# Five stacked graph layers on one core: one GpSimd add for both tiles of a granule, more of the tails on ScalarE, constants loaded by SyncE, and an interleaved last sweep

## The chip, the cores and the metric

The kernel runs on one core of one Trainium2 chip. The metric is the device time of one execution, in microseconds (us). A core has TensorE (PE), VectorE (DVE), ScalarE (ACT), GpSimd (POOL) and SyncE (SP), each with an instruction queue of its own; they meet only through semaphores.

## The reference

Four graph layers share one 4096x4096 float32 matrix `adj`, and each is followed by a residual sum and a layer normalisation. The features are 4096x128.

```python
def mlp(x, W1, b1, W2, b2, W3, b3):
    a = leaky_relu                         # slope 0.01
    return a(a(a(x @ W1 + b1) @ W2 + b2) @ W3 + b3)

u = x                                      # layer 0: three rounds, returns v
for _ in range(3):
    v = mlp(adj @ u, uv_W1, uv_b1, uv_W2, uv_b2, uv_W3, uv_b3)
    u = mlp(adj @ v, vu_W1, vu_b1, vu_W2, vu_b2, vu_W3, vu_b3)
x = layernorm(x + v)

A = adj + I; d = A.sum(axis=1) ** -0.5     # layer 1
x = layernorm(x + (d[:, None] * A * d[None, :] @ x) @ W.T + b)
e = 1 / sqrt(A.sum(axis=1))                # layer 2
x = layernorm(x + relu((e[:, None] * A * e[None, :]) @ (x @ W2) + b2))
x = layernorm(x + (adj.T @ x) / adj.sum(axis=0)[:, None])   # layer 3
```

## The kernel before

There are eight sweeps over the matrix: four of kind MLP_U, one MLP_LAST, CONV_1, CONV_2 and HYPER. A sweep computes, for each of 8 output blocks `i` of 512 nodes, the sum over 8 input blocks `j`. Tile (i, j) is loaded as one 1 MB transfer into one of five slots of `raw`, and is used in two halves, called granules, of 128x1024. A granule multiplies two 128x512 tiles. There are 368 loads and 1024 uses of granules: sweeps 1 to 6 need only 40 loads each, since a loaded tile also serves the next sweep where its input is known. In those stretches ("doubled") a granule is used twice in a row; at the opening of a sweep each is used once ("single").

A granule is split into float32r parts: ACT copies it to `mat_hi` (five slots), DVE subtracts to get `mat_lo`, and PE does three matmuls for each of two tiles (hi x hi, lo x hi, hi x lo). The features are split likewise into `u_hi` and `u_lo`. A granule in the set NATIVE skips the split: PE multiplies it in fp32 from `raw`, with the unsplit operand (`u_full`, or `x_res` in HYPER). SP loads the next tile into a slot once DVE has made the low half of its last granule, and once GpSimd has added it where it is counted.

128 of the granules of the first four sweeps are "counted": GpSimd adds their two 128x512 tiles into `row_sums` (an add each), and ACT's copy puts column sums into `col_sums`. Behind the fourth sweep PE adds `row_sums` over partitions with 64 matmuls of one column, in thirds behind three tail steps of the last MLP_U tail (31), and DVE and ACT make the degree scales (`row_degrees`, at use ROW_DEGREES). Later `row_sums` holds the layer's operand, under the name `u_full`. `x_res` holds first the transposed x, then the residual.

When the last granule of an output block is used, its *tail* runs: `evacuate` (ACT, or DVE where a part was saved), `leaky1` to `leaky3` with `dense2` and `dense3` or `natural` on PE, then for the normed kinds a sum, `moments` (DVE), `root` (ACT), `norm` and `normalise`, then `operand`, which makes `u_hi` (ACT) and `u_lo` (DVE) for the next sweep. Tails are numbered 0 to 63 in the order of their last use.

The order of all this is written out. `OPENING` gives the first tiles of a sweep as pairs of positions, with `n` for native. `TENSOR_PLACES`, `SCALAR_PLACES` and `VECTOR_PLACES` say, for each kind and for each of 8 tails, how many uses behind its last granule a step stands in that engine's queue. A split of a granule stands behind the use that frees its slot. Queues run in order, so a step that waits holds back the splits behind it.

## Time and profile before

| | |
|---|---|
| median of 3 runs | 1585.0 us (1583.36 to 1591.09) |
| the profiled execution, its own time | 1585.75 us |
| its span in the profile | 1583.8 us |
| mean granted clock of PE | 0.993 |
| busy: PE, DVE, ACT, POOL | 1558.2, 1186.8, 947.5, 521.3 us |
| from HBM | 390.86 MB, 248 GB/s |

Busy time is the time in which at least one instruction of the engine was under way. PE's matmuls overlap in its pipeline, so the distance between their starts says more of its rate. The granted clock is 1.0 for 2.4 GHz and 0.5 for 1.2 GHz.

### The profile page before, as it was taken

How to read it: one execution, taken by the hardware profiler on the slowest of the kernel's cores; microseconds unless marked ns; L12 is line 12 of the kernel's file. 1: busy time of each engine (PE TensorE's matmuls, PEld its weight loads, DVE VectorE, ACT ScalarE, POOL GpSimd, SP SyncE). 2: the span in 40 equal slices, each digit the busy share in tenths (PEclk: the TensorE clock that was granted, in tenths of full speed). 3: DMA queues.
4: the chain of work that ended last, by engine and by line, in shares of the span. 5: the costliest groups of instructions: out<-in, count | busy, mean ns of one | idle time of the engine just before them, and what ended most of it. 6: DMA issues, size and time to landing. Idle time of an engine off the chain costs nothing.

```text
span 1583.8 us, 19202 instructions
## 1 busy us (share of the span) xinstructions
PE 1558.2 (98%) x6822; PEld 1238.7 (78%) x6822; DVE 1186.8 (75%) x1435; ACT 947.5 (60%) x1525; POOL 521.3 (33%) x285
## 2 busy tenths in 40 slices
PE   8999999999999999999999999999999999999997
PEld 6778788788887888877888778886888776867776
DVE  6999975776658856688564787668866678988887
ACT  6865554754557555575554655555555456877775
POOL 0479963179742878428352000001000001000000
PEclk9999999999999999999999999999999999999999
DMA  9875665764557646586455566565756488979995
GB/s 372 332 300 215 262 214 211 265 221 178 205 194 289 214 161 213 189 295 210 174 202 206 210 235 218 200 221 215 281 181 218 175 345 322 370 294 399 360 375 216
DMA packets 57244, 394.19 MB, mean 249 GB/s; under 512 B 6528, under 2 KB 7168, under 8 KB 10176
## 3 DMA queue, kind: packets, MB, share of 16 engines
q1 hardware_dynamic: 55728, 390.42, 66.6%
q0 software_dynamic: 560, 1.84, 0.3%
q8 instruction: 56, 0.92, 0.2%
q10 hardware_dynamic: 864, 0.72, 0.1%
q14 instruction: 36, 0.29, 0.1%
HBM read 390.86 MB, written 2.10 MB: 248 GB/s over the span
## 4 chain that ended last, share of the span: by engine, by line
PE 87%; DVE 6%; POOL 4%; ACT 1%; DMA 1%; issue 1%; ACTq 0%; SPq 0%; POOLq 0%
PE acc L913 17%; PE acc L914 17%; PE acc L915 17%; PE part L915 8%; PE part L914 8%; PE part L913 8%; DVE mat_lo L632 4%; PE acc L909 4%; POOL row_sums L475 4%; PE tail L804 3%; PE tail L814 2%; DMA raw<-stream 1%; PE tail L824 1%; ACT mat_hi L503 1%; PE part L862 0%
## 5 line engine op out<-in xcount | busy, mean ns | idle before, releaser
L632 DVE TENSOR_TENSOR mat_lo<-raw,mat_hi 128x1024 fp32r<-128x1024 f32 x696 | 990.9, 1457 | 353.9 <-ACT mat_hi L503 256.7
L503 ACT ACTIVATE mat_hi<-raw 128x1024 fp32r<-128x1024 f32 x568 | 588.9, 1056 | 327.9 <-PE part L915 205.6
L475 POOL TENSOR_TENSOR row_sums<-row_sums,raw 128x512 f32<-128x512 f32 x256 | 491.0, 1918 | 347.8 <-DMA raw<-stream 323.9
L913 PE MATMUL acc<-mat_hi,u_hi 128*128 128x512 f32 x1392 | 576.2, 414 | 11.6 <-DVE mat_lo L632 9.1
L914 PE MATMUL acc<-mat_lo,u_hi 128*128 128x512 f32 x1392 | 543.9, 391 | 0.0
L915 PE MATMUL acc<-mat_hi,u_lo 128*128 128x512 f32 x1392 | 543.7, 391 | 0.0
L913 PEld LDWEIGHTS acc<-mat_hi,u_hi 128*128 128x128 f32 x1392 | 262.3, 188 | 85.8 <-issue 32.4
L914 PEld LDWEIGHTS acc<-mat_lo,u_hi 128*128 128x128 f32 x1392 | 262.4, 189 | 65.5 <-issue 15.6
L915 PEld LDWEIGHTS acc<-mat_hi,u_lo 128*128 128x128 f32 x1392 | 262.2, 188 | 55.5
L913 PE MATMUL part<-mat_hi,u_hi 128*128 128x512 f32 x576 | 232.0, 403 | 0.0
L507 ACT ACTIVATE mat_hi<-raw 128x512 fp32r<-128x512 f32 x256 | 159.3, 624 | 113.3 <-PE part L915 102.8
L915 PE MATMUL part<-mat_hi,u_lo 128*128 128x512 f32 x576 | 225.4, 391 | 0.0
L914 PE MATMUL part<-mat_lo,u_hi 128*128 128x512 f32 x576 | 225.3, 391 | 0.0
L469 POOL TENSOR_TENSOR raw<-raw,ident 128x512 f32<-128x512 f32 x16 | 22.6, 1413 | 472.6 <-DMA raw<-stream 472.6
L913 PEld LDWEIGHTS part<-mat_hi,u_hi 128*128 128x128 f32 x576 | 108.9, 189 | 25.5 <-issue 3.6
L914 PEld LDWEIGHTS part<-mat_lo,u_hi 128*128 128x128 f32 x576 | 108.8, 189 | 25.5 <-issue 3.6
L915 PEld LDWEIGHTS part<-mat_hi,u_lo 128*128 128x128 f32 x576 | 108.8, 189 | 22.8
L489 POOL DMA_DIRECT2D out_blocks<-sum_n x7 | 3.9, 564 | 235.8 <-ACT sum_n L572 235.8
L804 PE MATMUL tail<-out_t,w 128*128 128x512 f32 x144 | 73.1, 592 | 0.6 <-ACT out_t L548 0.6
L548 ACT ACTIVATE out_t<-tail,b_mlp 128x512 f32<-128x512 f32 x72 | 48.3, 675 | 8.1 <-PE tail L804 8.0
L548 ACT ACTIVATE out_t<-out_t,b_mlp 128x512 f32<-128x512 f32 x24 | 17.4, 724 | 59.6 <-DVE out_t L650 59.6
L507 ACT ACTIVATION_READ_ACCUMULATOR mat_hi<-raw 128x1 f32 x256 | 47.8, 187 | 0.0
(82 smaller groups left out, 663.9 us busy)
## 6 DMA issues: line engine op xcount, KB each, us to landing
raw<-stream SPq DMA_DIRECT2D x367, 1024.0 KB, 5.4
x_res<-stream SPq DMA_DIRECT2D x16, 256.0 KB, 6.3
out_blocks<-sum_n POOLq DMA_DIRECT2D x7, 256.0 KB, 6.0
raw<-stream SPq DMA_DIRECT2D x2, 512.0 KB, 6.0
w<-weights ACTq DMA_DIRECT2D x1, 448.0 KB, 8.9
out_blocks<-sum_n SPq DMA_DIRECT2D x1, 256.0 KB, 2.0
...
```

Of the source, the lines that this page charges most:

```text
L469: nc.gpsimd.tensor_tensor(diagonal_squares(load), diagonal_squares(load), over_tiles(ident[:]), ALU.add).then_inc(diagonal_added, 1)
L475: nc.gpsimd.tensor_tensor(row_sums[:, here], row_sums[:, here], raw_of(g)[:, t * BLOCK:(t + 1) * BLOCK], ALU.add).then_inc(row_added, 1)
L503: nc.scalar.activation(mat_hi[:, split_slot(g), :], raw_of(g), ACT.Copy).then_inc(hi_done, 1)
L507: done = nc.scalar.activation(mat_hi[:, split_slot(g), t * BLOCK:(t + 1) * BLOCK], raw_of(g)[:, t * BLOCK:(t + 1) * BLOCK], ACT.Copy, accu ...
L548: nc.scalar.activation(out_t[n % 2][:], source[:], ACT.Prelu, bias=b_mlp[:, bias:bias + 1], alpha=LEAK).then_inc(act_ready[k], 1)
L632: nc.vector.tensor_tensor(mat_lo[:, split_slot(g), :], raw_of(g), mat_hi[:, split_slot(g), :].bitcast(f32), ALU.subtract).then_inc(lo_done, 1)
L804: nc.tensor.matmul(where[:], w[:, (tail.sweep % 2) * 3 + k, :], out_t[n % 2][:], start=True, stop=True).then_inc(dense_done[k - 1], 1)
L814: done = nc.tensor.matmul(where[:, tile(c)], out_t[n % 2][:, tile(c)], w[:, layer, :], start=True, stop=True)
L909: done = nc.tensor.matmul(target[:], full[:, tile(jt)], raw_of(use.granule)[:, strip], start=start, stop=stop)
L913: nc.tensor.matmul(target[:], high[:, tile(jt)], hi, start=start, stop=False)
L914: nc.tensor.matmul(target[:], high[:, tile(jt)], lo, start=False, stop=False)
L915: done = nc.tensor.matmul(target[:], low[:, tile(jt)], hi, start=False, stop=stop)
```

## The change

1. GpSimd. `row_sums` and `x_res` become the two rows of one tile `sums`. A counted granule takes one add of 128x2x512: the first tile goes to `row_sums`, the second to `x_res`. `x_res` is cleared ahead of the first counted granule, once the transposed x has been used. After the last counted granule of a block of columns the second row is added to the first. The residual's loads wait for all of it.
2. Tails. ACT takes over `leaky3` of MLP_LAST (as `leaky_n`), `scale` and `normalise` of CONV_1 and `normalise` of MLP_LAST. DVE then also computes `shift` in these.
3. Constants. Six transfers move from ACT's queue at the start to SP's queue, one ahead of each of loads 7 to 12.
4. Order. New openings and places for all kinds. CONV_1 has five native tiles in place of three. HYPER gets an opening that interleaves three output blocks, so that input blocks 6 and 7 come late.

```diff
-TAILS_BEFORE_SCALED = BLOCKS * KINDS.index(CONV_2)
+TAILS_BEFORE_SCALED = BLOCKS * KINDS.index(CONV_1)
-SCALAR_SCALES = (CONV_2, HYPER)
+CONSTANTS_FROM = 7
+SCALAR_SCALES = (CONV_1, CONV_2, HYPER)
...
-    MLP_LAST: "33 00 01 11 10 45 54 55 23 32",
-    CONV_1: "10n 00 01 11 33 44 54n 32 55n 45 23",
-    HYPER: "",
+    MLP_LAST: "00 33 01 10 45 11 32 23 44 54 55",
+    CONV_1: "10n 33 00n 01 11 32 45 54 44n 22 55n 23n",
+    HYPER: "12 24 21 01 10 00 22 23 13 11 25 04 26 27 15 06 20 16 07 05 17 14 02",
...
-        return [v for i in outs for j in inputs for v in single(sweep, i, j)]
+        first = [(outs[int(a)], inputs[int(b)]) for a, b in OPENING[HYPER].split()]
+        rest = [(i, j) for i in outs for j in inputs if (i, j) not in first]
+        return [v for i, j in first + rest for v in single(sweep, i, j)]
...
+LAST_COUNTED = [max(g for g in COUNTED if LOADS[g // HALVES].i == i) for i in range(BLOCKS)]
 def adds_before(g):
-    return GRANULE_TILES * sum(c < g for c in COUNTED)
+    return sum(c < g for c in COUNTED) + sum(c < g for c in LAST_COUNTED)
...
-ROW_DEGREES = DEGREE_TAIL.done + 9
+ROW_DEGREES = DEGREE_TAIL.done + 10
...
-        x_res = sb("x_res", [P, NODES])
-        row_sums = sb("row_sums", [P, NODES])
+        sums = sb("sums", [P, HALVES, NODES])
+        row_sums, x_res = sums[:, 0, :], sums[:, 1, :]
...
-                        sp.wait_ge(x_natural, BLOCKS)
+                        sp.wait_ge(row_added, adds_before(GRANULES) + 2)
...
+                if CONSTANTS_FROM <= n < CONSTANTS_FROM + 6:
+                    load_constant(n - CONSTANTS_FROM)
...
-                    for t in range(GRANULE_TILES):
-                        pool.wait_ge(row_added, adds_before(g) + t + 1)
-                        nc.gpsimd.tensor_tensor(row_sums[:, here], row_sums[:, here],
-                                                raw_of(g)[:, t * BLOCK:(t + 1) * BLOCK],
+                    if g == COUNTED[0]:
+                        pool.wait_ge(x_natural, BLOCKS)
+                        nc.gpsimd.memset(x_res, 0.0).then_inc(row_added, 1)
+                    pool.wait_ge(row_added, adds_before(g) + 2)
+                    tiles = raw_of(g).rearrange("p (t n) -> p t n", t=GRANULE_TILES)
+                    nc.gpsimd.tensor_tensor(sums[:, :, here], sums[:, :, here], tiles, ALU.add).then_inc(row_added, 1)
+                    if g in LAST_COUNTED:
+                        pool.wait_ge(row_added, adds_before(g) + 3)
+                        nc.gpsimd.tensor_tensor(row_sums[:, here], row_sums[:, here], x_res[:, here],
                                                 ALU.add).then_inc(row_added, 1)
...
+                elif step == "leaky_n":
+                    act.wait_ge(zero_set, 1)
+                    act.wait_ge(natural_taken, n - FIRST_NORMED + 1)
+                    nc.scalar.activation(sum_n[n % 2][:], sum_n[n % 2][:], ACT.Prelu,
+                                         bias=zero[:], alpha=LEAK).then_inc(act_n_ready, 1)
...
-                if t == -1:
-                    load_constants()
```

What the tables of places do is seen in the queues. First DVE, from the end of the fourth sweep into the MLP_LAST opening: `mat_lo` is a low half, `out_t<-acc,partial` an evacuation, `degree` and `degree_inv` belong to the row degrees, `sum_n` to `var_eps` is the block of a tail from bias to moments. Before:

```order
L632 TENSOR_TENSOR mat_lo<-raw,mat_hi 128x1024 x7
L743 TENSOR_TENSOR u_lo<-tail,u_hi 128x512
L759 TENSOR_SCALAR degree<-part 128x32
...
L773 TENSOR_TENSOR conv_scale<-degree_inv,not_zero 128x32
L632 TENSOR_TENSOR mat_lo<-raw,mat_hi 128x1024
L650 TENSOR_TENSOR out_t<-acc,partial 128x512
L632 TENSOR_TENSOR mat_lo<-raw,mat_hi 128x1024 x4
L650 TENSOR_TENSOR out_t<-acc,partial 128x512
L632 TENSOR_TENSOR mat_lo<-raw,mat_hi 128x1024 x3
L656 TENSOR_TENSOR sum_n<-tail,b_rows 128x512
L661 SCALAR_TENSOR_TENSOR sum_n<-sum_n 128x512
L667 TENSOR_TENSOR sum_n<-sum_n,x_res 128x512
```

And now:

```order
L650 TENSOR_TENSOR mat_lo<-raw,mat_hi 128x1024 x3
L668 TENSOR_TENSOR out_t<-acc,partial 128x512
L755 TENSOR_SCALAR degree<-part 128x32
...
L769 TENSOR_TENSOR conv_scale<-degree_inv,not_zero 128x32
L650 TENSOR_TENSOR mat_lo<-raw,mat_hi 128x1024 x6
L668 TENSOR_TENSOR out_t<-acc,partial 128x512
L650 TENSOR_TENSOR mat_lo<-raw,mat_hi 128x1024 x2
L674 TENSOR_TENSOR sum_n<-tail,b_rows 128x512
L681 TENSOR_TENSOR sum_n<-sum_n,sums 128x512
L707 BN_STATS stats<-sum_n 128x6 x4
```

The row degrees now stand behind the evacuation of tail 32, and the leaky between bias and residual is gone from this queue. Behind that, up to the low half of the last single granule but one, come 2, 3 and 1 more low halves, with norm and the block of tail 33 between them; before, it was 4, 1 and 1.

Second ACT, the same place in the program, now:

```order
L526 ACTIVATE mat_hi<-raw 128x1024 x2
L568 ACTIVATE out_t<-out_t,b_mlp 128x512
L630 ACT_TABLE_LOAD
L630 ACTIVATE degree_root<-degree_safe 128x32
L526 ACTIVATE mat_hi<-raw 128x1024 x3
L568 ACTIVATE out_t<-tail,b_mlp 128x512
L526 ACTIVATE mat_hi<-raw 128x1024 x3
L568 ACTIVATE out_t<-out_t,b_mlp 128x512
L526 ACTIVATE mat_hi<-raw 128x1024 x2
L550 ACTIVATE sum_n<-sum_n,zero 128x512
```

The table load comes behind leaky1 of tail 32 (L568), and L550 is `leaky_n`, between DVE's bias and DVE's sum.

Third SP at the start, now (L441 are the constants):

```order
L441 DMA b_mlp<-mlp_biases 128x6
L467 DMA raw<-stream 128x2048
L441 DMA w<-weights 128x896
L467 DMA raw<-stream 128x2048
L441 DMA ident<-constants 128x128
L467 DMA raw<-stream 128x2048
L441 DMA b_rows<-row_biases 128x128
```

Before, these six stood in ACT's queue between its fifth and its sixth `mat_hi`.

## Rows read from the trace of the kernel before

**Rows 1.** The page: busy us of each engine, share of the span, instructions.

```profile
PE 1558.2 (98%) x6822; PEld 1238.7 (78%) x6822; DVE 1186.8 (75%) x1435; ACT 947.5 (60%) x1525; POOL 521.3 (33%) x285
```

**Rows 2.** Timeline of PE from 322.99 us: start us, us, instruction.

```profile
322.99 0.39 PE L913 MATMUL acc<-mat_hi,u_hi 128*128 128x512 f32 x1
...
324.35 0.39 PE L913 MATMUL part<-mat_hi,u_hi 128*128 128x512 f32 x1
```

**Rows 3.** The chain: two native granules, start us and us.

```profile
1079.80 3.43 PE acc L909 x8
```

**Rows 4.** Timeline of PE in the opening; in brackets the idle time before it.

```profile
21.20 0.47 PE L913 MATMUL acc<-mat_hi,u_hi 128*128 128x512 f32 x1 [1.22 <-DVE mat_lo L632]
```

**Rows 5.** Timeline of ACT in the opening; ACTq is its queue issuing DMAs.

```profile
15.44 0.38 ACTq L517 DMA_DIRECT2D b_mlp<-mlp_biases  x1
...
18.73 1.06 ACT L503 ACTIVATE mat_hi<-raw 128x1024 fp32r<-128x1024 f32 x1 [2.24 <-issue]
```

**Rows 6.** Lines L475, L632 (ns min/median/max), the memset, and PE at 175 us.

```profile
L475 POOL TENSOR_TENSOR row_sums<-row_sums,raw x256: 1275/2092/2379, 56.2 to 840.9; 128x512 f32<-128x512 f32 x128
...
L632 DVE TENSOR_TENSOR mat_lo<-raw,mat_hi x696: 1207/1226/2323, 8.2 to 1569.3; 128x1024 fp32r<-128x1024 f32 x174
...
L460 POOL MEMSET row_sums<- 128x4096 f32 x1 | 3.5, 3512 | 0.0
...
175.29 0.47 PE L913 MATMUL acc<-mat_hi,u_hi 128*128 128x512 f32 x1 [0.62 <-DVE mat_lo L632]
```

**Rows 7.** Windows: stretch, PE, PEld, DVE, ACT, POOL busy, PEclk, DMA share, GB/s.

```profile
120.00:160.00 40.00, 39.84 (x176) 32.11 (x176) 38.62 (x21) 24.22 (x52) 38.00 (x19) 1.00 0.59 220
```

**Rows 8.** Windows again, of the middle and of the stretches with a lower clock.

```profile
440.00:480.00 40.00, 40.00 (x179) 32.56 (x178) 23.10 (x17) 20.42 (x39) 13.33 (x7) 1.00 0.57 205
...
880.00:920.00 40.00, 35.93 (x170) 28.85 (x170) 30.38 (x64) 23.80 (x32) 0.00 (x0) 0.95 0.70 258
920.00:960.00 40.00, 39.99 (x169) 32.44 (x170) 31.89 (x63) 20.54 (x30) 0.00 (x0) 0.93 0.65 228
...
1400.00:1440.00 40.00, 37.78 (x152) 28.81 (x151) 33.42 (x57) 30.40 (x44) 0.69 (x1) 0.96 0.86 342
```

**Rows 9.** Timeline of PE in the MLP_LAST opening.

```profile
908.51 1.16 PE L814 MATMUL tail<-w,out_t 128*128 128x128 f32 x8 [0.67 <-ACT out_t L548]
...
920.01 0.77 PE L913 MATMUL acc<-mat_hi,u_hi 128*128 128x512 f32 x1 [3.08 <-DVE mat_lo L632]
```

**Rows 10.** Timelines of ACT (first row) and DVE in the same stretch.

```profile
885.14 1.28 ACT L610 ACT_TABLE_LOAD   x1
...
886.95 0.19 DVE L759 TENSOR_SCALAR degree<-part 128x32 f32<-128x32 f32 x1 [1.10 <-PE part L862]
...
890.01 1.22 DVE L632 TENSOR_TENSOR mat_lo<-raw,mat_hi 128x1024 fp32r<-128x1024 f32 x1
...
893.58 2.36 DVE L632 TENSOR_TENSOR mat_lo<-raw,mat_hi 128x1024 fp32r<-128x1024 f32 x2 [1.74 <-ACT mat_hi L503]
...
903.98 0.68 DVE L656 TENSOR_TENSOR sum_n<-tail,b_rows 128x512 f32<-128x512 f32 x1
904.70 0.69 DVE L661 SCALAR_TENSOR_TENSOR sum_n<-sum_n 128x512 f32<-128x512 f32 x1
...
907.55 4.62 DVE L632 TENSOR_TENSOR mat_lo<-raw,mat_hi 128x1024 fp32r<-128x1024 f32 x4
...
912.90 1.12 DVE L735 TENSOR_SCALAR x_res<-sum_n,moments,rstd 128x128 f32<-128x128 f32 x4
...
918.64 1.22 DVE L632 TENSOR_TENSOR mat_lo<-raw,mat_hi 128x1024 fp32r<-128x1024 f32 x1
```

**Rows 11.** Timeline of PE: two waits for a tail.

```profile
971.90 1.12 PE L804 MATMUL tail<-out_t,w 128*128 128x512 f32 x2 [0.41 <-ACT out_t L548]
...
1347.97 1.16 PE L824 MATMUL tail<-w,out_t 128*128 128x128 f32 x8 [0.79 <-DVE out_t L650]
```

**Rows 12.** Timeline of PE in the HYPER opening.

```profile
1409.76 0.50 PE L913 MATMUL acc<-mat_hi,u_hi 128*128 128x512 f32 x1 [2.08 <-DVE u_lo L743]
```

More of the change, by code:

```diff
@@ L194 @@
 TENSOR_PLACES = {
-    MLP_U: {"dense2": (3, 3, 4, 2, 4, 2, 3, 1), "dense3": (9, 5, 8, 7, 10, 10, 13, 7), "natural": (11, 9, 16, 10, 12, 12, 22, 8)},
-    MLP_LAST: {"dense2": (2, 6, 3, 3, 1, 3, 5, 2), "natural": (6, 7, 5, 6, 4, 7, 11, 2)},
-    CONV_1: {"natural": (3, 5, 3, 4, 2, 4, 4, 5)},
-    CONV_2: {"natural": (11, 10, 6, 9, 2, 13, 6, 4)},
-    HYPER: {"natural": (3, 6, 7, 9, 10, 5, 12, 14)},
+    MLP_U: {"dense2": (3, 4, 5, 6, 9, 2, 4, 2), "dense3": (9, 7, 7, 9, 14, 10, 11, 3), "natural": (11, 11, 15, 11, 19, 13, 18, 7)},
@@ L200 @@
+    MLP_LAST: {"dense2": (2, 2, 3, 3, 7, 4, 7, 0), "natural": (7, 6, 8, 7, 9, 14, 12, 1)},
+    CONV_1: {"natural": (3, 8, 2, 4, 4, 8, 2, 5)},
+    CONV_2: {"natural": (5, 14, 9, 6, 4, 12, 9, 7)},
+    HYPER: {"natural": (5, 9, 11, 7, 13, 8, 11, 17)},
 }
 SCALAR_PLACES = {
-    MLP_U: {"leaky1": 0, "leaky2": (4, 4, 5, 3, 5, 3, 4, 2), "leaky3": (10, 6, 9, 8, 11, 11, 14, 8), "operand": (12, 10, 17, 11, 13, 13, 23, 9)},
-    MLP_LAST: {"leaky1": 0, "leaky2": (3, 7, 4, 4, 2, 4, 6, 3), "root": (11, 10, 9, 7, 10, 17, 12, 3), "operand": (13, 14, 15, 16, 15, 19, 24, 7)},
@@ L204 @@
[L204 to L206 removed]
+    MLP_U: {"leaky1": 0, "leaky2": (4, 5, 6, 7, 10, 3, 5, 3), "leaky3": (10, 8, 8, 10, 15, 11, 12, 4), "operand": (12, 12, 16, 12, 20, 14, 19, 8)},
@@ L207 @@
+    HYPER: {"evacuate": 0, "scale": (6, 10, 12, 8, 14, 9, 12, 18), "root": (11, 19, 24, 19, 16, 15, 16, 24), "normalise": (15, 24, 28, 23, 19, 17, 18, 33)},
 }
 VECTOR_PLACES = {
-    MLP_U: {"evacuate": 0, "operand": (11, 9, 18, 11, 13, 13, 28, 9)},
-    MLP_LAST: {"evacuate": 0, "bias": (7, 8, 6, 7, 5, 8, 12, 3), "leaky3": (7, 8, 6, 7, 5, 8, 12, 3), "sum": (7, 8, 6, 7, 5, 8, 12, 3), "moments": (7, 8, 7, 7, 5, 10, 12, 3), "norm": (11, 10, 9, 7, 10, 17, 12, 3), "normalise": (11, 10, 9, 8, 10, 18, 15, 3), "operand": (13, 14, 15, 16, 15, 19, 24, 7), "next_bias": (15, 21, 18, 17, 17, 19, 26, 14)},
@@ L211 @@
[L211 to L213 removed]
+    MLP_U: {"evacuate": 0, "operand": (11, 11, 16, 12, 21, 13, 18, 7)},
@@ L214 @@
+    HYPER: {"evacuate": 0, "sum": (9, 13, 16, 14, 14, 10, 13, 22), "moments": (9, 13, 16, 14, 14, 10, 13, 22), "norm": (11, 19, 24, 19, 16, 15, 16, 24)},
 }
-ROW_DEGREES = DEGREE_TAIL.done + 9
+ROW_DEGREES = DEGREE_TAIL.done + 10
 COLUMN_DEGREES = TAILS[FIRST_NORMED + BLOCKS + 2].done + 8
@@ L338, in gnn_stack @@
         ones_set = sem("ones_set")
+        zero_set = sem("zero_set")
         warm_set = sem("warm_set")
@@ L555, in tail_step @@
                         act.wait_ge(out_stored[n % 2], 16 * ((n - FIRST_HYPER) // 2))
-                    scale = {CONV_2: conv2_scale, HYPER: hyper_scale}[kind]
+                    scale = {CONV_1: conv1_scale, CONV_2: conv2_scale, HYPER: hyper_scale}[kind]
                     if kind == HYPER:
```

85 lines of the change are left out of this document (31 added, 54 removed).

## Prediction

> **What bounds the kernel now.** Read the shares of the engines first. TensorE (PE) is busy for 1558.2 of 1583.8 us, VectorE (DVE) for 75% and GpSimd (POOL) for 33% [rows 1]. A busy PE need not be a PE at its peak, so look next at the spacing of its instructions: in the middle of the run a granule of six matmuls starts 1.36 us after the last one, 0.227 us for a matmul [rows 2]. From 200 to 840 us PE has no idle time at all; one stretch of 40 us stands in [rows 8] for 16 like it. Nothing that spares DVE, ScalarE (ACT) or GpSimd there can move the end. A granule in native fp32 (two matmuls in place of six) takes longer: 3.43 us for two, 1.715 us each [rows 3].
>
> So the change can win only where PE waits or runs at half clock. PE is idle for 25.6 us in all, and the places are few:
> - the opening: 1.22 us idle at 21.20 us, waiting for a low half (mat_lo) from DVE [rows 4];
> - the first sweep, 60 to 180 us: some waits of 0.4 to 0.6 us, one of them at 175.29 us [rows 6]. In this stage DVE and GpSimd are both full: 38.6 and 38.0 of 40 us [rows 7];
> - the opening of the MLP_LAST sweep behind the row degrees: 3.08 us idle before 920.01 us [rows 9]. The granted clock is 0.95 and 0.93 in the two stretches of 40 us there [rows 8], so 2.0 + 2.8 = 4.8 us of full clock are lost; most of the second figure follows that idle time;
> - single waits for a tail, 0.41 us at 971.90 and 0.79 us at 1347.97 [rows 11];
> - the opening of the HYPER sweep: 2.08 us idle before 1409.76, waiting for DVE's u_lo [rows 12], and a clock of 0.96, 1.6 us, in that stretch [rows 8].
>
> An idle time in these rows begins at a modelled end. Counted from start to start, less 0.23, each is 0.16 us longer. I use that: 1.4, 3.2, 0.6, 0.9 and 2.2 us.
>
> **The change part by part.**
>
> Native granules. CONV_1 uses 10 of them instead of 6, the other sweeps as many as before. Four more at 1.715 - 1.36 us: **+1.4 us**, on the path, since PE is the bound. What they save is one ACT and one DVE split each in a stretch where neither is short.
>
> SyncE's constants. ACT issues six DMAs from 15.44 us on, and its next mat_hi starts at 18.73 after 2.24 us idle put down to issue [rows 5]; PE's wait at 21.20 follows from it. Without them that mat_hi can start at 16.5 and its low half is ready before PE asks: **-1.4 us**. In exchange SP issues six more DMAs between its loads, 0.4 to 0.6 us each. Its ring of five slots covers that. ACT's first tail step waits for the last constant. That one now leaves just ahead of load 12, about 37 us, and should land about when ACT comes to it, 39 to 40 us; a microsecond late costs nothing, as PE needs this step 4 us later. The price without that cover would be 1 to 3 us.
>
> GpSimd's adds. Before, 256 adds of 512 columns: 1.275 us the shortest, 2.09 the median. DVE's mat_lo takes 1.226 us as a rule and 2.32 at worst, and the long ones are those beside GpSimd's adds [rows 6]. A low half is 1.14 us of pipelined time and a granule's two adds take about 4.3 us when both engines are at work, in which DVE gets through two. So the adds cost DVE about 4.3 - 2.3 = 2.0 us for each counted granule. After, there are 128 adds of 2x512. The column count is the same, so the toll on DVE stays near 2.0 us. GpSimd itself saves one start and one hand-over in each pair. No row prices them: 0.25 us is what the shortest add has above the 1.0 that it costs DVE, and 0.9 would be saved if a pair waited behind one DVE instruction in place of two. Over the 14 granules between 112 and 174 us that is 3 to 13 us. The wait at 175 us comes behind GpSimd holding the raw slot, so it can go: -1.0. Against it: eight final adds (GpSimd has hundreds of idle us later), and a memset of the second row, 128x4096, 3.5 us in the row of the first one [rows 6]. In the code it stands behind the wait for the first counted load, so it runs at about 56 us, where DVE is just getting short. It may take nothing from DVE or all of 3.5 us. The nearest row, the add, would have it near the upper end, but PE starves in earnest only from 72 us on and DVE still has a buffer of five low halves; I take +1.0. Together **0**, from -2 to +3.5.
> By the Trainium skill, Advanced Engine Details and Errata, § GPSIMD Details, GpSimd shares one read and one write interface with DVE, in conflict with DVE instructions that have two SBUF inputs. Mat_lo is such an instruction and its 1.23 and 2.32 us agree. The rule speaks against any gain for DVE from merging adds, and by it this term would be 0 or above.
>
> The MLP_LAST opening. Here I follow DVE, since PE waits for its low halves. Before, from its first low half behind the row degrees at 890.01 to the end of the one that PE waits for (918.64 + 1.22) are 29.9 us: 14 low halves at 1.14 = 16.0; two evacuations, 1.4; two blocks from the bias to var_eps of 3.6 (903.98 to 907.55); one norm with normalise, 1.8 (from 912.1, where the four low halves of 907.55 end, to 914.0); and twice 1.74 us waiting for ACT, which itself waits for the evacuation [rows 10]. After, by the order of the instructions, the same chain holds 14 low halves again (6, 2, 2, 3 and 1) 16.0; one evacuation 0.7; two blocks in which DVE's leaky (0.69) is replaced by a wait for ACT's (0.7 and two hand-overs of 0.05 to 0.1), 3.7 each; norm with shift and without normalise, 1.0; one wait of 1.74 and small ones, 2.0. That is 27.1. But the chain starts later. Before, the row degrees take DVE from 886.95 to 890.01. That was 0.2 us after the start of PE's use 564. They now stand behind the evacuation of tail 32, which waits for the end of use 565 (2.7 us), a low half that is under way then (1.0) and 0.7 of its own: 4.4 us after that start, 4.2 later. In addition and the ACT table load of 1.28 us, which was over by 886.42 [rows 10], comes behind ACT's leaky1 of that tail (0.7), in DVE's way for 1.3 us more. The start moves by 5.5 us, the length by -2.8, and the last single granule before the doubled ones is one use later, which gives back 1.36. **+1.4 us**: moving work from DVE to ACT is eaten by the ping-pong of bias, leaky and sum, and by the place of the row degrees. The idle piece stays over 3 us, so I keep the lost clock as it is. Ends: -6 (no hole, no lost clock) and +3.
>
> Later tails. Dense2 of tail 36 moves from 1 to 9 uses behind its last granule, natural of tail 52 from 2 to 4: both waits [rows 11] go, -0.6 and -0.9. In CONV_1, sums and normalise leave DVE; dense2 of tail 39 now stands directly behind its last granule and PE must wait some 0.9 us for ACT's leaky1, in place of a like wait for natural. **-1.5**, and -0.5 for small waits around 1080 and 180 us: **-2.0**.
>
> The HYPER opening. Before, PE goes to input blocks 6 and 7 at the 13th and 15th use and needs u_lo of tails whose last granules were 25 and 15 uses back. After, they come 37 and 27 uses behind. By the rate of DVE: over the 40 uses up to the wait it had 38 low halves (43.3) and about 4 tails at 4.6 us (18.4), 61.7 us against 58.7 us of PE work, and PE waited about 3. After, over 52 uses, 48 x 1.14 + 18.4 = 73.1 against 75.7. So no more hole, no fall of the clock: -2.2 - 1.6 and -0.5 of small waits. Taken at **-4.3**, at least -1.
>
> Sum: 1.4 - 1.4 + 0 + 1.4 - 2.0 - 4.3 = -4.9. The profiled execution took 1585.75, 0.75 above the median of 1585.0. So 1580.9 and, on the scale of the median, **1580 us**.
>
> **The rivals.** Half a per cent, 7.9 us, is about what a measurement can tell from no change; the limits are 1577.1 and 1592.9.
> - The MLP_LAST opening clears. For it: a tail there loses 0.69 + 1.12 - 0.23 = 1.6 us on DVE, and its steps are more evenly spread over the uses. Against it: the chain above. Then its 3.2 us, the wait of 0.8 us at 908.51 [rows 9] and about 2.9 us of clock go, with 1 us left over: this term is -6 in place of +1.4, and the time is 1572.5.
> - The wide add is slower than two. GpSimd's two-row operands are strided, and no row shows one. The adds at 112 to 174 us are already the bound of that stretch. Each 0.1 us over the 4.3 of a pair delays the raw slots by 1.4 us over 14 granules. From 5.3 us for an add on, PE loses 13 us there, and the result is slower than before: 1594. Against it: 38 of 40 us hold no time but the adds, and half of each goes to the port.
> - The HYPER order only moves the hole. DVE's margin is 2.6 us over 52 uses, and it also stands still whenever it waits for ACT's u_hi. Then PE waits for a mat_lo later and only 1 us is won: 1584.
>
> **How the numbers follow.** The forecast 0.43, MLP_LAST cleared 0.33, HYPER hole moved 0.12, wide add or the memset slower 0.12. The range must reach the first rival with some of the first sweep's gain, and the bounds of the memset above the forecast: 1570 to 1589. Faster: 0.33 and 0.07 of the forecast, 0.40. Same: 0.36 and 0.12, 0.48. Slower: 0.12.
>
> **What would show it.** PE without idle time at 20 us and a granted clock of 1.00 over the HYPER opening (steps two and six). In the MLP_LAST opening still an idle piece of about 3 us before a low half and a stretch at 0.93; if it is gone, the step on the ping-pong failed. GpSimd's 2x512 adds at 3.4 to 4.1 us in the crowded stretch; at 5 the second rival holds. A mat_lo beside the memset of 3 us or more would show that the memset holds the port. I am wrong as a whole if a sweep between 200 and 840 us, now without any gap, gains one.

## The result and the profile after

The kernel after takes 1614.36 us (median of 4 runs, 1610.24 to 1618.32) against 1587.88 for the kernel before beside it (1583.36 to 1591.09). The recorded ratio is 1.0186, 95% interval 1.0164 to 1.0208: slower by 1.9% (the two medians alone give 1.0167), where 1580 had been forecast and 1589 was the upper bound. The profiled execution took 1610.24 us, with a span of 1608.5 and a mean granted clock of 0.995.

The page of the kernel after: busy time by engine, the chain that ended last, and three groups (line, engine, operation, count, busy us, mean ns, idle time before and its releaser).

```profile
PE 1563.6 (97%) x6814; PEld 1235.5 (77%) x6814; DVE 1224.0 (76%) x1351; ACT 982.0 (61%) x1625; POOL 442.0 (27%) x167
...
PE 81%; DVE 14%; ACT 3%; issue 1%; DMA 0%; ACTq 0%; DVEq 0%
...
L650 DVE TENSOR_TENSOR mat_lo<-raw,mat_hi 128x1024 fp32r<-128x1024 f32 x692 | 1050.7, 1553 | 309.7 <-ACT mat_hi L526 241.7
...
L909 PE MATMUL acc<-mat_hi,u_hi 128*128 128x512 f32 x1384 | 571.1, 413 | 28.2 <-DVE mat_lo L650 27.9
...
L496 POOL TENSOR_TENSOR sums<-sums,raw 128x1024 f32<-128x1024 f32 x128 | 387.9, 3031 | 405.0 <-DMA raw<-stream 393.0
```

Against [rows 1], GpSimd (POOL) has become less busy, 442 us for 521, and VectorE (DVE) more, although work was taken from its tails. PE waits 27.9 us for a mat_lo of the kind `acc`. Where it waits is seen in its timeline in the first sweep, and later.

```profile
70.97 0.47 PE L909 MATMUL acc<-mat_hi,u_hi 128*128 128x512 f32 x1 [1.70 <-DVE mat_lo L650]
74.29 0.47 PE L909 MATMUL acc<-mat_hi,u_hi 128*128 128x512 f32 x1 [1.70 <-DVE mat_lo L650]
...
354.51 1.12 PE L800 MATMUL tail<-out_t,w 128*128 128x512 f32 x2 [1.75 <-ACT out_t L568]
...
743.12 0.47 PE L909 MATMUL acc<-mat_hi,u_hi 128*128 128x512 f32 x1 [0.89 <-DVE mat_lo L650]
753.28 1.13 PE L800 MATMUL tail<-out_t,w 128*128 128x512 f32 x2 [1.74 <-ACT out_t L568]
```

The windows, in the columns of [rows 7], show the same for two stretches: the one of [rows 7], where PE was busy for 39.84 us and made 176 matmuls, and an earlier one. Now PE has 33.26 and 31.33 us in them, at full clock, while DVE stays full and GpSimd is *less* busy. The third row is the earlier stretch in the kernel before.

```profile
120.00:160.00 40.00, 33.26 (x145) 25.12 (x144) 39.12 (x19) 22.83 (x49) 26.89 (x9) 1.00 0.56 193
...
60.00:100.00 40.00, 31.33 (x132) 23.12 (x130) 39.76 (x17) 23.29 (x47) 31.46 (x11) 1.00 0.64 233
...
60.00:100.00 40.00, 38.88 (x170) 30.41 (x168) 39.76 (x22) 29.29 (x59) 33.50 (x16) 1.00 0.73 272
```

And two engines beside each other, from the memset of the second row on (GpSimd and DVE, start us, us; xN is a run of N that follow one another without idle time):

```profile
56.99 3.53 POOL L493 MEMSET sums<- 128x4096 f32 x1 [52.67 <-DMA raw<-stream]
57.14 1.23 DVE L650 TENSOR_TENSOR mat_lo<-raw,mat_hi 128x1024 fp32r<-128x1024 f32 x1 [0.43 <-ACT mat_hi L526]
58.98 0.69 DVE L739 TENSOR_TENSOR u_lo<-tail,u_hi 128x512 fp32r<-128x512 f32 x1 [0.62 <-ACT u_hi L599]
59.59 1.22 DVE L650 TENSOR_TENSOR mat_lo<-raw,mat_hi 128x1024 fp32r<-128x1024 f32 x1
60.60 12.46 POOL L496 TENSOR_TENSOR sums<-sums,raw 128x1024 f32<-128x1024 f32 x4
61.04 14.24 DVE L650 TENSOR_TENSOR mat_lo<-raw,mat_hi 128x1024 fp32r<-128x1024 f32 x5 [0.24 <-ACT mat_hi L530]
```

Beside the memset a low half takes its usual 1.23 us. Beside the adds five take 14.24 us, the longest 3.44, and PE's waits come 3.33 us apart. That is one low half of 1.14 us and some 2.2 us of add: the two engines alternate, one whole instruction each.

To find where the time went I use one figure for every run, *PE's stall*: the sum, over a range of uses, of the distance from one matmul's start to the next beyond its nominal distance (0.227 us for a split matmul, 0.429 for a native one). It takes in idle time and half clock alike.

| uses | stage | before | after |
|---|---|---|---|
| 0 to 16 | opening | 3.7 | 0.7 |
| 16 to 32 | first tail, last constant | 0.0 | 1.4 |
| 32 to 60 | first sweep | 3.5 | 11.2 |
| 60 to 100 | first sweep | 0.4 | 8.5 |
| 100 to 556 | sweeps 1 to 4 | 2.0 | 14.0 |
| 556 to 586 | degrees, MLP_LAST opening | 11.2 | 12.9 |
| 586 to 896 | later tails | 3.1 | 1.2 |
| 896 to 912 | HYPER opening | 4.6 | 0.0 |
| all | | 33.3 | 56.5 |

Uses 912 to 1023 have no row. The rows add up to 28.5 and 49.9 us; the rest of the last line, 4.8 and 6.6, is not split up here.

So 28 us more are lost where the counted granules are (uses 32 to 556), and the rest of the change has gained a few. Of those 28, the experiments have to say whether they belong to the wide add, to the new order of sweeps 1 to 4, or to the strided operands.

### The profile page after: what moved, and what is told of

Read it like the earlier page. It is cut to its first block, busy times and chain, and to the rows that moved or that the text cites. A ratio compares the mean times of both kernels' runs of the same rounds, so it can differ in the third digit from the quotient of the medians.

```text
span 1608.5 us, 19091 instructions
## 1 busy us (share of the span) xinstructions
PE 1563.6 (97%) x6814; PEld 1235.5 (77%) x6814; DVE 1224.0 (76%) x1351; ACT 982.0 (61%) x1625; POOL 442.0 (27%) x167
## 4 chain that ended last, share of the span: by engine, by line
PE 81%; DVE 14%; ACT 3%; issue 1%; DMA 0%; ACTq 0%; DVEq 0%
PE acc L909 16%; PE acc L911 16%; PE acc L910 16%; DVE mat_lo L650 13%; PE part L909 7%; PE part L911 7%; PE part L910 7%; PE acc L905 5%; PE tail L800 3%; PE tail L810 2%; ACT mat_hi L526 1%; PE tail L820 1%; ACT mat_hi L530 1%; DVE out_t L668 0%; PE part L858 0%
## 5 line engine op out<-in xcount | busy, mean ns | idle before, releaser
L650 DVE TENSOR_TENSOR mat_lo<-raw,mat_hi 128x1024 fp32r<-128x1024 f32 x692 | 1050.7, 1553 | 309.7 <-ACT mat_hi L526 241.7
L909 PE MATMUL acc<-mat_hi,u_hi 128*128 128x512 f32 x1384 | 571.1, 413 | 28.2 <-DVE mat_lo L650 27.9
L496 POOL TENSOR_TENSOR sums<-sums,raw 128x1024 f32<-128x1024 f32 x128 | 387.9, 3031 | 405.0 <-DMA raw<-stream 393.0
L909 PE MATMUL part<-mat_hi,u_hi 128*128 128x512 f32 x576 | 236.2, 410 | 0.0
L487 POOL TENSOR_TENSOR raw<-raw,ident 128x512 f32<-128x512 f32 x16 | 25.6, 1597 | 456.1 <-DMA raw<-stream 456.1
L905 PE MATMUL acc<-raw,sums 128*128 128x512 f32 x176 | 78.9, 592 | 0.0
L568 ACT ACTIVATE out_t<-out_t,b_mlp 128x512 f32<-128x512 f32 x24 | 17.4, 724 | 85.5 <-DVE out_t L668 85.5
L905 PEld LDWEIGHTS acc<-raw,sums 128*128 128x128 f32 x176 | 33.1, 189 | 34.3 <-issue 32.6
```

What stands on the lines that cost most here:

```text
L487: nc.gpsimd.tensor_tensor(diagonal_squares(load), diagonal_squares(load), over_tiles(ident[:]), ALU.add).then_inc(diagonal_added, 1)
L496: nc.gpsimd.tensor_tensor(sums[:, :, here], sums[:, :, here], tiles, ALU.add).then_inc(row_added, 1)
L568: nc.scalar.activation(out_t[n % 2][:], source[:], ACT.Prelu, bias=b_mlp[:, bias:bias + 1], alpha=LEAK).then_inc(act_ready[k], 1)
L650: nc.vector.tensor_tensor(mat_lo[:, split_slot(g), :], raw_of(g), mat_hi[:, split_slot(g), :].bitcast(f32), ALU.subtract).then_inc(lo_done, 1)
L905: done = nc.tensor.matmul(target[:], full[:, tile(jt)], raw_of(use.granule)[:, strip], start=start, stop=stop)
L909: nc.tensor.matmul(target[:], high[:, tile(jt)], hi, start=start, stop=False)
```

## The experiments

All ratios are to the kernel before, run on the same chip beside it; an edit is against the kernel after where nothing else is said. Runs of one kernel lie up to 11 us apart, and the profiled ones differ, by the granted clock, in half-clock stretches of 3.4 to 10.2 us that start between 867 and 925 us, even where their code there is the same; so a term of 2 us is read from the stall of a stage and not from a median.

### Two adds in place of the wide one

```diff
-                    pool.wait_ge(row_added, adds_before(g) + 2)
-                    nc.gpsimd.tensor_tensor(sums[:, :, here], sums[:, :, here], tiles, ALU.add).then_inc(row_added, 1)
+                    for t in range(GRANULE_TILES):
+                        pool.wait_ge(row_added, adds_before(g) + t + 2)
+                        nc.gpsimd.tensor_tensor(sums[:, t, here], sums[:, t, here],
+                                                raw_of(g)[:, t * BLOCK:(t + 1) * BLOCK],
+                                                ALU.add).then_inc(row_added, 1)
```

> The changed kernel with two adds of 128x512 for a counted granule again (one into each row of sums), all else as changed. Grain theory (a GpSimd add keeps DVE's mat_lo waiting for as long as the whole add, so an add of 2.2 us starves PE where two of 1.05 do not): the 26 us that PE gained in waits over uses 0 to 556 go, no mat_lo above 2.4 us, about 1583 us, 5 below the kernel before. Order theory (the new openings and places of the first four sweeps cost it): it stays at 1614. Operand theory (the two-row operand is slow): goes too, 1583.

Measured: 1584.92 us, ratio 0.9996 (0.9977 to 1.0014). The stall of uses 32 to 60 falls from 11.2 to 4.3 us, that of 60 to 100 from 8.5 to 0.6. The whole loss hangs on this one instruction. The adds and the low halves, and the window from 60 to 100 us, in which PE now has 38.17 us in place of 31.33:

```profile
L655 DVE TENSOR_TENSOR mat_lo<-raw,mat_hi 128x1024 fp32r<-128x1024 f32 x692 | 995.0, 1470 | 333.5 <-ACT mat_hi L531 247.8 <-ACT mat_hi L535 78.2
L499 POOL TENSOR_TENSOR sums<-sums,raw 128x512 f32<-128x512 f32 x256 | 504.6, 1971 | 266.2 <-DMA raw<-stream 241.3
```

```profile
60.00:100.00 40.00, 38.17 (x166) 29.76 (x166) 39.11 (x22) 28.32 (x58) 33.55 (x16) 1.00 0.68 266
```

GpSimd is 117 us *busier* with its 256 small adds than with 128 wide ones, and the ratio falls from 1.0186 to 0.9996.

### The wide add alone, in the kernel before

The edit is the GpSimd part of the change (the two rows, the memset, the wide add, the final adds) on the kernel before, with its own order, tails and constants.

```diff
+        sums = sb("sums", [P, HALVES, NODES])
+        row_sums, x_res = sums[:, 0, :], sums[:, 1, :]
...
-                    for t in range(GRANULE_TILES):
-                        pool.wait_ge(row_added, adds_before(g) + t + 1)
-                        nc.gpsimd.tensor_tensor(row_sums[:, here], row_sums[:, here],
+                    nc.gpsimd.tensor_tensor(sums[:, :, here], sums[:, :, here], tiles, ALU.add).then_inc(row_added, 1)
```

> The kernel before with only GpSimd's part of the change (one add of 128x2x512, the second memset, the eight last adds). Grain and operand theory: about 26 us more than before, 1612 to 1616, mat_lo up to 3.4 us. Order theory: within 3 us of the kernel before, 1588.

Measured: 1607.72 us, ratio 1.0136 (1.0113 to 1.0159), which is +21.5 us of 1584 where about 26 had been expected. Its stall is 55.2 us in all, 10.8 and 8.6 in uses 32 to 60 and 60 to 100. So the wide add costs this with the old order as well; the order of the later sweeps only says in which of them the waits fall.

### The same width without strides

```diff
-                    nc.gpsimd.tensor_tensor(sums[:, :, here], sums[:, :, here], tiles, ALU.add).then_inc(row_added, 1)
+                    first = min(LOADS[load].i, BLOCKS - 2) * BLOCK
+                    both = slice(first, first + GRANULE)
+                    nc.gpsimd.tensor_tensor(row_sums[:, both], row_sums[:, both], raw_of(g), ALU.add).then_inc(row_added, 1)
```

> The changed kernel, its wide add with plain operands: one add of 128x1024 columns that lie side by side, into the first row alone (the row sums are mixed up by this, so the degrees are not the reference's). Grain theory: as slow as the changed kernel, 1610 to 1618, adds of 3.19 us beside mat_lo of 3.4. Operand theory: adds get shorter, under 2.8 us beside DVE, and the time falls to 1590 or below.

Measured: 1611.17 us, ratio 1.0161 (1.0136 to 1.0186). Adds and low halves are as long as after:

```profile
L651 DVE TENSOR_TENSOR mat_lo<-raw,mat_hi 128x1024 fp32r<-128x1024 f32 x692 | 1055.2, 1559 | 304.8 <-ACT mat_hi L527 239.5 <-ACT mat_hi L531 58.0
L497 POOL TENSOR_TENSOR sums<-sums,raw 128x1024 f32<-128x1024 f32 x128 | 390.4, 3050 | 400.4 <-DMA raw<-stream 388.2
```

### The strides without the width

```diff
+                    for t in range(2):
+                        part_of = slice(t * (BLOCK // 2), (t + 1) * (BLOCK // 2))
+                        nc.gpsimd.tensor_tensor(sums[:, :, here][:, :, part_of], sums[:, :, here][:, :, part_of],
+                                                tiles[:, :, part_of], ALU.add).then_inc(row_added, 1)
```

> The changed kernel with two adds of 128x2x256 for a granule: two-row operands, but 512 columns to an add. Grain theory: as the kernel with two adds of 512 plain columns, about 1583, mat_lo at most 2.4 us. Operand theory: stays near 1610. Order theory: stays at 1614.

Measured: 1583.38 us, ratio 0.9987 (0.9971 to 1.0003), and adds of 1955 ns on average:

```profile
L501 POOL TENSOR_TENSOR sums<-sums,raw 128x512 f32<-128x512 f32 x256 | 500.4, 1955 | 268.0 <-DMA raw<-stream 242.8
```

With the run before it this closes the question of the strides: wide and plain is slow, short and strided is fast. What counts is how many columns one instruction has.

### Nearly no adds

```diff
-                    nc.gpsimd.tensor_tensor(sums[:, :, here], sums[:, :, here], tiles, ALU.add).then_inc(row_added, 1)
+                    nc.gpsimd.tensor_tensor(sums[:, :, here][:, :, 0:8], sums[:, :, here][:, :, 0:8],
+                                            tiles[:, :, 0:8], ALU.add).then_inc(row_added, 1)
```

> The changed kernel with each wide add cut to 128x2x8 columns: GpSimd hardly uses the port (the row sums are left out but for 8 columns of each block, so the degrees are not the reference's). It shows what all counted adds together cost PE. Grain theory: no mat_lo above 1.5 us, no waits of PE in uses 32 to 556, so 4 to 7 us below the kernel with two adds of 512, 1577 to 1580. If the port theory is wrong and the holes come from the order, waits in uses 32 to 100 stay.

Measured: 1577.29 us, ratio 0.9957 (0.9942 to 0.9972). This is the floor of this theory: no stall at all in uses 32 to 140, and low halves of 1234 ns on average. Measured from here, by the ratios, two short adds cost about 6 us (0.9996 against 0.9957) and the wide one about 36 (1.0186).

### Four small adds

The same loop with four strips of 256 columns for each granule.

```diff
+                    for t in range(4):
+                        strip = raw_of(g)[:, t * 256:(t + 1) * 256]
+                        target = sums[:, t // 2, here][:, (t % 2) * 256:(t % 2 + 1) * 256]
+                        nc.gpsimd.tensor_tensor(target, target, strip, ALU.add).then_inc(row_added, 1)
```

> The changed kernel with four adds of 128x256 for a granule. Grain theory: mat_lo at most about 1.8 us, DVE loses no more per granule than with two (1.28 us) and PE waits in uses 32 to 100 no longer than with two adds (4.9 us). Against it each add has its fixed part, 0.2 to 0.3 us, so GpSimd may become the bound in the first sweep (four adds beside DVE at 1.1 to 1.3 us, 5 us a granule against 4.4) and hold the raw slots back: then waits of ACT for transfers and 2 to 10 us lost. About 1584, 1581 to 1594.

Measured: 1603.24 us, ratio 1.0126 (1.0108 to 1.0145). The time missed, by 9 us above the range, but the expectation had named the way in which it could. DVE is disturbed less than by longer adds, its low halves take 1341 ns, but it now waits for ScalarE (ACT), and ACT for loads, whose slots GpSimd has not freed: SyncE's waits for these adds sum to 319 us, against 130 with two adds.

```profile
L655 DVE TENSOR_TENSOR mat_lo<-raw,mat_hi 128x1024 fp32r<-128x1024 f32 x692 | 909.3, 1341 | 437.3 <-ACT mat_hi L531 293.3 <-ACT mat_hi L535 136.3
L501 POOL TENSOR_TENSOR sums<-sums,raw 128x256 f32<-128x256 f32 x512 | 603.5, 1179 | 190.8 <-DMA raw<-stream 144.0 <-POOL sums L504 0.4
```

```profile
120.00:160.00 40.00, 31.79 (x131) 25.18 (x129) 22.85 (x17) 20.73 (x44) 29.94 (x25) 0.91 0.55 211
```

DVE's 22.85 us of 40 in that window set it apart from the wide add, where it was 39.12. The 0.91 in it is part of the price: PE's clock is at half for 10.2, 6.8 and 3.4 us from 87.2, 128.2 and 162.3 us on, and in no other version between 60 and 860 us. By width of an add, from these runs (min, median and mean of one add in ns; *toll* is the sum of what the low halves of sweeps 0 to 3 take over their usual time, divided by the 128 counted granules):

| adds for a granule | columns of one | min | median | mean | one granule, mean us | toll, us | ratio |
|---|---|---|---|---|---|---|---|
| four | 256 | 723 | 1522 | 1179 | 4.72 | 0.58 | 1.0126 |
| two | 512 | 1267 | 2097 | 1971 | 3.94 | 1.28 | 0.9996 |
| one | 1024 | 2372 | 3188 | 3031 | 3.03 | 1.75 | 1.0186 |

### The MLP_LAST opening: row degrees, and the leaky

Both on the version with two adds. First the row degrees one use earlier, as in the kernel before.

```diff
-ROW_DEGREES = DEGREE_TAIL.done + 10
+ROW_DEGREES = DEGREE_TAIL.done + 9
```

> The kernel with two adds of 512 and the row degrees one use earlier, at the place they had before (ahead of the evacuation of tail 32). Chain theory (the late start of DVE's chain makes the hole in the MLP_LAST opening): DVE starts its low halves 4 to 5.5 us earlier, PE's hole there shrinks from over 3 us to under 1, waits of uses 566 to 586 from 7 to 9.6 us down to 2 to 4. 1579 to 1581. If the bias, leaky and sum ping-pong makes the hole, it stays within 1 us.

Measured: 1584.88 us, ratio 1.0007 (0.9991 to 1.0023). Uses 566 to 586 hold 9.3 us of stall. My expectation missed. DVE's timeline says why, first with two adds alone, then with the degrees early as well:

```profile
894.73 6.90 DVE L655 TENSOR_TENSOR mat_lo<-raw,mat_hi 128x1024 fp32r<-128x1024 f32 x6
...
893.92 0.68 DVE L673 TENSOR_TENSOR out_t<-acc,partial 128x512 f32<-128x512 f32 x1
896.34 6.92 DVE L655 TENSOR_TENSOR mat_lo<-raw,mat_hi 128x1024 fp32r<-128x1024 f32 x6 [1.74 <-ACT mat_hi L531]
```

PE starts use 564 at 885.37 us in the first and at 887.19 in the second. The row degrees are over 3.8 us earlier by that clock (5.6 us behind the use in place of 9.4), but the evacuation that now follows them keeps ACT, and DVE waits 1.74 us for ACT's copy. So the run of six low halves starts 9.2 us behind use 564 in place of 9.4: the edit did not move the start that it was meant to move, and is no test of it.

Then the leaky of that kind back on DVE, so that bias, leaky and sum need no hand-over.

```diff
-                elif step == "leaky_n":
-                    act.wait_ge(zero_set, 1)
...
+                elif step == "leaky3":
+                    dve.wait_ge(natural_taken, norm_n + 1)
+                    nc.vector.scalar_tensor_tensor(sum_n[n % 2][:], sum_n[n % 2][:], LEAK, sum_n[n % 2][:],
+                                                   ALU.mult, ALU.max).then_inc(act_n_ready, 1)
```

> The kernel with two adds of 512 and the third leaky of MLP_LAST back on DVE. Chain theory: DVE does 0.69 us itself in place of a wait of 0.85 for each of two tails, so the hole in the MLP_LAST opening shrinks by at most 0.5 us and the time does not move, 1584. Ping-pong theory (ACT, held in its queue by the wait for DVE's bias, makes its copies late): the hole falls by 1.5 us or more.

Measured: 1582.76 us, ratio 0.9991 (0.9973 to 1.0008); 8.1 us in the same uses. Across all kernels these uses hold 5.8 to 9.7 us, and two with the same code there (the wide-add version of the kernel before, and the kernel before itself) hold 5.8 and 8.0. Neither edit stands out of that spread. The last wait of this opening, in front of use 583, stays at 3.2 us of idle time with the degrees early and at 3.1 with the leaky on DVE, so the ping-pong is not what makes it; a chain that really starts earlier was not tried.

### The constants back on ScalarE, and an earlier place on SyncE

```diff
-                if CONSTANTS_FROM <= n < CONSTANTS_FROM + 6:
-                    load_constant(n - CONSTANTS_FROM)
...
+                if t == -1:
+                    load_constants()
```

> The kernel after with two adds of 128x512 for each granule and with the six constants back in ScalarE's queue at the start. If SyncE's constants win what the first traces show: PE's stall in uses 0 to 16 comes back (0.7 to 1.4 with SyncE's, 3.7 in the kernel before) and that of uses 16 to 32 (1.7 with SyncE's) goes to 0, so the net of the move is a microsecond at most, and the ratio 0.999 to 1.001. Rival, that the move is worth its predicted 1.4 us or more: the sum over uses 0 to 32 is 2 us or more above that of the two adds alone.

Measured: 1584.76 us, ratio 1.0001 (0.9990 to 1.0011), with 2.1 us of stall in uses 0 to 32 (2.1 and 0.0), against 3.1 with two adds and SyncE's constants (1.4 and 1.7). The edit undone is not measurable in the time. How the gain is given back is seen after, on ACT and PE:

```profile
43.60 0.69 ACT L568 ACTIVATE out_t<-acc,b_mlp 128x512 f32<-128x512 f32 x1 [3.46 <-DMA b_rows<-row_biases]
...
44.34 1.13 PE L800 MATMUL tail<-out_t,w 128*128 128x512 f32 x2 [1.04 <-ACT out_t L568]
```

Put at loads 5 to 10, with two adds of 2x256 and the leaky on DVE, the wait is gone:

```diff
-CONSTANTS_FROM = 7
+CONSTANTS_FROM = 5
```

> The kernel after with its wide adds made two adds of 128x2x256, the leaky of MLP_LAST given back to VectorE, and the constants one load further on each moved to loads 5 to 10. The theory that only the length of GpSimd's instructions cost the time: PE's stall beyond its nominal rate, 33.3 us in the kernel before and 29.4 with the two adds of 128x2x256 alone, falls to 26 to 28, since the last constant lands about 2 us earlier and leaky1 of tail 0 no longer waits for it (uses 16 to 32 from 2.1 to under 1 us). Ratio to the kernel before 0.995 to 1.0. Rival, that what is left lies in the half-clock stretches around the MLP_LAST opening, which no edit so far has moved: ratio 0.999 as for the two adds alone, and uses 566 to 586 still hold 8 to 10 us.

Measured: 1585.57 us, ratio 1.0003 (0.9989 to 1.0017). The stall of uses 0 to 32 is 0.7 us, as expected, the total 27.1; the median does not show it, which is nearer to what the rival said.

### The last sweep alone, and with CONV_2

On the kernel before: only `OPENING[HYPER]`, its three tables of places and the four lines that use the opening.

```diff
-    HYPER: "",
+    HYPER: "12 24 21 01 10 00 22 23 13 11 25 04 26 27 15 06 20 16 07 05 17 14 02",
```

> The kernel before with nothing but the interleaved opening of the last sweep and its places. If that part of the change does what the prediction said of it: the stall of uses 896 to 912 goes from 4.6 us to about 0, no half-clock stretch after 1400 us, PE's total stall 33.3 to about 28.5, time 1579 to 1581, ratio 0.997. Rival, that the hole only moves: the stall appears between use 912 and the end of the sweep, ratio 1.0.

Measured: 1583.20 us, ratio 0.9993 (0.9981 to 1.0005). Neither the expectation nor its rival came true: the stall stays where it was, 4.4 us in uses 896 to 912, and so does a half-clock stretch of 3.4 us at 1403.7. The wait has changed its name. PE first, then DVE ahead of it (the second row of the low halves ends at 1406.67, its first one, at 1.22 us, at 1403.27):

```profile
1403.41 0.48 PE L915 MATMUL acc<-mat_hi,u_hi 128*128 128x512 f32 x1 [2.36 <-DVE mat_lo L634]
...
1398.07 1.22 DVE L634 TENSOR_TENSOR mat_lo<-raw,mat_hi 128x1024 fp32r<-128x1024 f32 x1
1399.20 0.68 DVE L686 TENSOR_TENSOR sum_n<-sum_n,b_rows 128x512 f32<-128x512 f32 x1
1399.92 0.69 DVE L689 SCALAR_TENSOR_TENSOR sum_n<-sum_n,x_res 128x512 f32<-128x512 f32 x1
...
1402.05 4.62 DVE L634 TENSOR_TENSOR mat_lo<-raw,mat_hi 128x1024 fp32r<-128x1024 f32 x4
```

Before, PE waited at use 910 for the u_lo of [rows 12]; now it waits at use 905 for the low half that stands behind a CONV_2 tail's block of sum and moments.

Then the openings and places of both CONV_2 and HYPER, still on the kernel before.

```diff
-    CONV_2: "10n 00 43 01n 22 11 21 50n 44 23 45n 20 30 41n 42 40 32 33 51n 52n 66 76 67 54n 53 55n 77 31",
+    CONV_2: "10 00n 43 22 01n 11 23 44 30 21 45 50 20 40 41n 42 32 66 33 52n 77 51n 55n 67 76n 54n 53 31n",
...
-    CONV_2: {"natural": (11, 10, 6, 9, 2, 13, 6, 4)},
+    CONV_2: {"natural": (5, 14, 9, 6, 4, 12, 9, 7)},
```

> The kernel before with the openings and places of both CONV_2 and HYPER taken from the kernel after, and nothing else. The interleaved last sweep alone left 4.4 us of stall in uses 896 to 912 and a half-clock stretch, now behind a wait for a mat_lo. If the places of the CONV_2 tails are what it also needs (the last tails' steps spread over other uses, so that VectorE's low halves are not behind them), the stall of uses 896 to 912 goes to about 0, no half-clock stretch after 1400 us, and in a profiled run that is otherwise like the one before the time is 1579 to 1581; ratio 0.9970 to 0.9985. Rival, that it was something before CONV_2 (normalise and scale of CONV_1 on ScalarE, its native tiles) that let VectorE enter the last sweep ahead: the stall stays at 4 us or more and the ratio is 1.0.

Measured: 1580.74 us (12 runs), ratio 0.9977 (0.9964 to 0.9990), as expected, with CONV_1 left as it was, so the rival is out. It is the only version here whose interval lies clear below 1, apart from the one that leaves out most of the row sums. The stall of uses 896 to 912 is 0.0, the total 25.6, and the windows show PE full at full clock through the opening:

```profile
1380.00:1420.00 40.00, 40.00 (x168) 30.60 (x167) 37.88 (x68) 32.52 (x48) 0.00 (x0) 1.00 0.87 349
1400.00:1440.00 40.00, 40.00 (x173) 31.80 (x172) 36.40 (x37) 32.94 (x42) 0.00 (x0) 1.00 0.95 391
```

Against [rows 8] the second of these has 1.00 for 0.96 and 40.00 for 37.78 us of PE. This version beats the kernel before by 0.2%, and the kernel after by far more.

## Why the prediction was wrong

**The step that failed is "GpSimd's adds: 0", from -2 to +3.5.** By the profiled executions it is +22 to +31.5: +21.9 from the kernel before to the one with the wide add alone (1607.66 against 1585.75), and to the kernel after +27.2 from the version with two adds of 2x256 (1610.24 against 1583.07) and +31.5 from the one with two of 512 (1578.76, the fastest of its ten runs); by the ratios about +21.5 and +30. The traces themselves, over uses 0 to 556, say +26 (35.8 against 9.7 us of stall).

Its reasoning went: the column count is the same, so the toll on DVE stays near 2.0 us for a granule. The measured toll, a mean over all counted granules of which only the crowded ones pay in full, was 1.23 before and 1.75 after. But even the toll is the wrong quantity. What decides is how the time is *shared* where both engines have work queued. They then take turns by whole instructions. With two adds a period is one low half and half a granule's add. GpSimd's timeline of the kernel before has nine of them in a row, 19.37 us, 2.15 each:

```profile
112.30 19.37 POOL L475 TENSOR_TENSOR row_sums<-row_sums,raw 128x512 f32<-128x512 f32 x9 [7.83 <-DMA raw<-stream]
```

With the wide add it is 3.33 us. Where each granule is used once, PE wants a new low half every 1.36 us [rows 2]. Both periods are over that, so PE starves in either kernel once its stock of up to five low halves is gone, but the wait ahead of one use is nearly three times as long: 1.70 us at 70.97 and 74.29 after, against this before:

```profile
72.13 0.47 PE L913 MATMUL acc<-mat_hi,u_hi 128*128 128x512 f32 x1 [0.61 <-DVE mat_lo L632]
```

In a doubled stretch PE wants one every second use, 2.72 us; 2.15 is under that and only 3.33 is over it. Of what uses 32 to 556 lose more than before, some 16 us stand ahead of granules used once, 5 ahead of doubled ones and 5 ahead of steps of tails, as the waits at 354.51 and 753.28. So the stretch from 200 to 840 us, which had no idle time before, gained some too. In the same time GpSimd gets a granule done in 3.33 us in place of 4.3, a gain that nobody waits for. The other side fits too, though only one run shows it: with four adds a granule costs GpSimd four turns, at a median add of 1.52 us some 6 us, and slots of raw come free late. By the shortest adds the work of a granule is much the same in all three (2.9, 2.5 and 2.4 us for four, two and one); the length of one turn is not.

I had the pieces. The group [rows 6] gave a low half of 1.226 or 2.32 us, and 2.32 is the usual time and one add's share on top; the same arithmetic with an add twice as long gives 3.4, and [rows 7] had DVE at 38.62 of 40 us. A DVE with 1.4 us to spare in 40 is no place for an assumption that the toll stays.

**The second rival ("the wide add is slower than two")** had the right sign and edit, with the wrong mechanism. It wanted an add of 5.3 us; the adds took 3.19 at the median, faster than a pair, and its strides are innocent. Its test in "what would show it" (3.4 to 4.1 us fine, 5 us bad) would have passed this add. The last test named there did speak: a wait between 200 and 840 us, at 354.51 and 753.28.

**The memset** was taken at +1.0 from 0 to 3.5. The low half at 57.14 us, wholly inside it, took 1.23 us: 0, as far as holding DVE goes. That sentence of "what would show it" decided it.

**The Trainium skill**, Advanced Engine Details and Errata, § GPSIMD Details, has GpSimd and DVE in conflict over a shared interface where DVE's instruction has two SBUF inputs. The traces agree, with 1.14 against 3.33 us between low halves; and DVE's u_lo, which reads one of its inputs from PSUM in those sweeps, is 0.69 us at the longest, beside adds of any width. I drew from it that merging gives DVE no gain. It holds as far as that; I did not ask what it does to the length of a turn.

**Native granules**, +1.4: no run isolates it. The four more are there, at a start-to-start distance that is 0.36 us over a split granule's each.

**Constants**, -1.4: uses 0 to 16 gain 3.0 us (3.7 to 0.7), uses 16 to 32 give back 1.4. The sentence "a microsecond late costs nothing" failed: the last constant landed at 43.6 us, not at 39 to 40. The opening of the kernel before holds 1.5 to 3.7 us of stall in uses 0 to 16 in four kernels that share it, so the net is 1 us or less, and putting the constants back moved no median.

**The MLP_LAST opening**, +1.4: the stall went from 11.2 to 12.9, +1.7, and the idle piece of 3.2 us before 950.93 and the lower clock are there as forecast.

```profile
950.93 0.77 PE L909 MATMUL acc<-mat_hi,u_hi 128*128 128x512 f32 x1 [3.20 <-DVE mat_lo L650]
```

```profile
940.00:980.00 40.00, 36.43 (x149) 29.00 (x150) 30.02 (x58) 26.20 (x43) 0.00 (x0) 0.91 0.69 242
```

The first rival (this hole clears, 0.33) is out. DVE's chain, of which these are the first and the last low halves, bears out most of the working:

```profile
923.66 6.90 DVE L650 TENSOR_TENSOR mat_lo<-raw,mat_hi 128x1024 fp32r<-128x1024 f32 x6
...
949.57 3.49 DVE L650 TENSOR_TENSOR mat_lo<-raw,mat_hi 128x1024 fp32r<-128x1024 f32 x3
```

From 923.66 to the end of the low half that PE waits for (949.57 + 1.22) it is 27.1 us long, as forecast. It starts 9.9 us behind the start of use 564 in place of 3.2, so 6.7 later where 5.5 was forecast. What is not shown is the blame: without the ping-pong the last wait stays at 3.1 us, and the experiment on the row degrees did not move the chain's start. The spread of 5.8 to 9.7 us between kernels is larger than the term, so that +1.7 met +1.4 is in part luck.

**Later tails**, -2.0: 3.1 to 1.2, -1.9.

**The HYPER opening**, -4.3: the stall went from 4.6 to 0.0, and PE is busy for all of 40 us at 1.00 from 1400 us on.

```profile
1400.00:1440.00 40.00, 40.00 (x172) 30.66 (x171) 38.30 (x78) 33.24 (x53) 0.00 (x0) 1.00 0.83 328
```

The size was right and the working was not. It credited the order alone, by counting how far back inputs 6 and 7 lie; the order alone leaves 4.4 us, which is the rival "the HYPER order only moves the hole". The sum of DVE's work over 52 uses hid where in these uses a block of 2.85 us stands (sum and moments, 1399.20 to 1402.05 in the run with HYPER's order alone). With CONV_2's tables the hole is gone, and the two together are worth -3.6 us by the ratio (0.0023 of 1583.8; the medians lie 3.1 apart). Which entry of CONV_2's it is, the opening or the places, was not tried.

**The sum.** Without the wide add the change is level: 0.9996, 0.9987, 1.0003, 1.0001, 1.0007 and 0.9991 in six versions with short adds. Their traces have 25 to 35 us of stall against 33.3, and 1.4 us of native work on top. So the -4.9 forecast for the whole is at best -1 to -2 (0.9991 and 0.9987), and it lies below what the medians can show. The tables of CONV_2 and HYPER by themselves gave -3.6, so the other parts together seem to give some of it back; the native granules (+1.4) and the MLP_LAST opening (+1.7 of stall) are candidates, and no run separates them.
